# Field-by-map tiles of 2 x 64 with the maps in PSUM, and split remainders on GpSimd, in a three-layer feature-interaction tower

## The diff under test

Tiles of layers 1 and 2 are now 2 fields by 64 maps. The map operand is the same for all 20 tiles: ScalarE writes it once into PSUM (`hb`), into both halves of the partitions, and the trip through `h_rows` is gone. The field operand `xa` has 20 tiles instead of 5, in one buffer, loaded piece by piece after the layer-2 products of the chunk before. Products are instructions of 2 or 3 tiles. Of 47 tiles 27 are split: 12 in each of layers 1 and 2, with lows on GpSimd, and 3 in layer 0, with products in PSUM (`zd`) and lows on VectorE. Between layers 1 and 2 of a chunk stands layer 0 of the next one. GpSimd does four lows, eight gathers, four lows, two gathers per chunk. The MLP runs per 256 samples instead of 128.

```diff
-SPLIT_OPS = ((1,), (0, 1), (0, 1))
-PLAIN_OPS = ((0,), (2, 3, 4), (2, 3, 4))
-ORDER = ((0, 1), (2, 0, 3, 1, 4), (2, 0, 3, 1, 4))
-PLAIN_RING, SPLIT_RING, ACC_RING = 4, 2, 4
+P1, P2, P3 = Op("pool", 0, 3), Op("pool", 3, 3), Op("pool", 6, 3)
+P4 = Op("pool", 9, 3)
+F1, F2, F3 = Op("plain", 12, 3), Op("plain", 15, 3), Op("plain", 18, 2)
+D0 = Op("dve", 0, 3)
+FA, FB = Op("plain", 3, 2), Op("plain", 5, 2)
...
+PRODUCTS = ((D0, FA, FB), (P1, F1, P2, F2, P3, F3, P4), (P1, F1, P2, F2, P3, F3, P4))
+MATMULS = ((FA, FB, D0), (F1, P1, F2, P2, F3, P3, P4), (F1, P1, F2, P2, F3, P3, P4))
...
+PLAIN_RING, POOL_RING, SPLIT_RING, ACC_RING = 3, 2, 4, 2
...
-        xa = sb("xa", [P, 2, QI, N])
-        hb = [sb(f"hb{n}", [P, RJ, N]) for n in (1, 2)]
+        xa = sb("xa", [P, TILES, N])
+        zp = sb("zp", [P, PLAIN_RING, 3, N])
+        zs = sb("zs", [P, POOL_RING, 3, N])
+        zh = sb("zh", [P, SPLIT_RING, 3, N], F32R)
+        zl = sb("zl", [P, SPLIT_RING, 3, N], F32R)
...
+        hb = [ps(f"hb{n}", [P, N]) for n in (1, 2)]
+        zd = ps("zd", [P, 3, N])
...
+            def load_xa(c, op):
+                sp.dma_start(xa[:, op.tile0:op.tile0 + op.tiles],
+                             window(x_rows[c, op.tile0:op.tile0 + 1], [[TILES * N, 2], [0, H], [1, op.tiles * N]])
+                             ).then_inc(xa_loaded[op], 16)
...
+                if c + 1 < CHUNKS:
+                    for op in PRODUCTS[2]:
+                        product_done(2, c, op)
+                        load_xa(c + 1, op)
...
+            def low(layer, c, op):
+                n, slot = POOL_NO[layer, c, op], SPLIT_NO[layer, c, op] % SPLIT_RING
+                pool.wait_ge(high_ready, SPLIT_NO[layer, c, op] + 1)
+                nc.gpsimd.tensor_tensor(zl[:, slot, 0:op.tiles], zs[:, n % POOL_RING, 0:op.tiles],
+                                        zh[:, slot, 0:op.tiles].bitcast(F32), ALU.subtract).then_inc(pool_low, 1)
...
+            for c in range(CHUNKS):
+                for op in PRODUCTS[1]:
+                    if op.kind == "pool":
+                        low(1, c, op)
+                if c + 3 < CHUNKS:
+                    gather(c + 3, range(FIRST_GATHERS))
+                for op in PRODUCTS[2]:
+                    if op.kind == "pool":
+                        low(2, c, op)
+                if c + 3 < CHUNKS:
+                    gather(c + 3, range(FIRST_GATHERS, GATHERS))
...
+                return (xa[:, op.tile0:op.tile0 + op.tiles, :],
+                        hb[layer - 1][:].unsqueeze(1).to_broadcast([P, op.tiles, N]))
...
+                elif op.kind == "pool":
+                    n = POOL_NO[layer, c, op]
+                    if n >= POOL_RING:
+                        dve.wait_ge(pool_low, n - POOL_RING + 1)
+                    nc.vector.tensor_tensor(zs[0:rows, n % POOL_RING, 0:op.tiles], a, b, ALU.mult).then_inc(split_product, 1)
...
+            for c in range(CHUNKS):
+                layer12(1, c)
+                if c + 1 < CHUNKS:
+                    layer0(c + 1)
+                if c >= 1:
...
+                    sums(c - 1)
+                layer12(2, c)
...
-                relu(hst[rows, :], src[rows, :], layer).then_inc(h_copied, 1)
-                act.wait_ge(h_copied, n + 1)
-                act.dma_start(h_rows[layer][x.g, x.k], hst[rows, :]).then_inc(h_stored[layer], 16)
+                relu(hb[layer][low_rows, :], src, rows, layer)
+                relu(hb[layer][high_rows, :], src, rows, layer).then_inc(hb_ready[layer], 1)
```

More of the change, by code:

```diff
@@ L88, in count_before @@
[L88 to L102, removed]
@@ L105, in split_no, with __init__ @@
[L105 to L110, removed]
+BATCH_CHUNKS = 8
+NB = BATCH_CHUNKS * B
+BATCHES = CHUNKS // BATCH_CHUNKS
+STORES = 4
+FIRST_GATHERS = 8
+class Op:
+    def __init__(self, kind, tile0, tiles):
+        self.kind, self.tile0, self.tiles = kind, tile0, tiles
+P1, P2, P3 = Op("pool", 0, 3), Op("pool", 3, 3), Op("pool", 6, 3)
@@ new lines @@
+P4 = Op("pool", 9, 3)
+F1, F2, F3 = Op("plain", 12, 3), Op("plain", 15, 3), Op("plain", 18, 2)
+D0 = Op("dve", 0, 3)
+FA, FB = Op("plain", 3, 2), Op("plain", 5, 2)
+OPS = ((D0, FA, FB), (P1, P2, P3, P4, F1, F2, F3), (P1, P2, P3, P4, F1, F2, F3))
+L0_UV = {D0: (1, 1), FA: (0, 0), FB: (0, 2)}
+PRODUCTS = ((D0, FA, FB), (P1, F1, P2, F2, P3, F3, P4), (P1, F1, P2, F2, P3, F3, P4))
+MATMULS = ((FA, FB, D0), (F1, P1, F2, P2, F3, P3, P4), (F1, P1, F2, P2, F3, P3, P4))
+SPLITS = [sum(op.tiles for op in ops if op.kind != "plain") for ops in OPS]
@@ new lines, with numbered @@
+PLAINS = [sum(op.tiles for op in ops if op.kind == "plain") for ops in OPS]
+SPLIT_AT = (0, SPLITS[0], SPLITS[0] + SPLITS[1])
+LAYERS = [(0, 0)]
+for _c in range(CHUNKS):
+    LAYERS += [(1, _c)] + ([(0, _c + 1)] if _c + 1 < CHUNKS else []) + [(2, _c)]
+LAYER_NO = {layer: n for n, layer in enumerate(LAYERS)}
+def numbered(orders, kinds):
+    places = {}
+    for layer, c in LAYERS:
+        for op in orders[layer]:
+            if op.kind in kinds:
+                places[layer, c, op] = len(places)
+    return places
@@ L113, in build @@
+PLAIN_NO = numbered(PRODUCTS, ("plain",))
+SPLIT_NO = numbered(PRODUCTS, ("pool", "dve"))
+POOL_NO = numbered(PRODUCTS, ("pool",))
+DVE_NO = numbered(PRODUCTS, ("dve",))
+USED_NO = numbered(MATMULS, ("plain", "pool", "dve"))
+PLAIN_OP = {n: key for key, n in PLAIN_NO.items()}
+SPLIT_OP = {n: key for key, n in SPLIT_NO.items()}
+PLAIN_RING, POOL_RING, SPLIT_RING, ACC_RING = 3, 2, 4, 2
 def build(nc, io):
@@ L245, in hb_of, with rows_of @@
[L245 to L255, removed]
+        def rows_of(layer):
+            return ROWS0 if layer == 0 else P
+        raw = [flat(zs[0:ROWS0, 0])[:, 0:SPLITS[0] * S], zp[:, 1:3].rearrange("p r t n -> p (r t n)")[:, 0:SPLITS[1] * S],
+               wt12[:, 0:SPLITS[2] * S]]
@@ L258, in _ @@
+        w0b = flat(zs[0:ROWS0, 1])[:, 0:(SPLITS[0] + PLAINS[0]) * S]
+        MLP = [(wt1, "wt1"), (wt1d[:], "wt1d"), (wt2, "wt2"), (wt3[:], "wt3"), (bt1[:], "bt1"), (bt2[:], "bt2"),
+               (dense, "dense")]
+        MLP_STEP = {BATCH_CHUNKS * (m + 1) + 1: m for m in range(BATCHES - 1)}
+        PIECES = T1 + T2 + 1
         @block.sync
         def _(sp):
[L260 to L262 removed]
@@ L286, in used @@
[L286 to L310, removed]
-                    load_hb(2, n2)
@@ L313, in _, with product_done @@
-            c0, c1 = Chunk(0, 0), Chunk(0, 1)
-            sp.dma_start(ids[:], io["ids"][0]).then_inc(ids0_loaded, 16)
-            sp.dma_start(raw[0], flat(io["w0a"][:, TILES0[0]:])).then_inc(w_loaded[0], 16)
-            sp.dma_start(flat(wp0[:]), flat(io["w0a"][:, 0:TILES0[0]])).then_inc(w_loaded[0], 16)
+            def product_done(layer, c, op):
+                if op.kind == "plain":
+                    sp.wait_ge(plain_ready, PLAIN_NO[layer, c, op] + 1)
+                else:
+                    sp.wait_ge(split_product, SPLIT_NO[layer, c, op] + 1)
@@ new lines, in store_x, with load_l0 @@
+            def store_x(c):
+                sp.wait_ge(xt_copied, c + 1)
+                for start, half, es in ((0, 0, E), (0, 1, E), (FP, 0, 3), (FP, 1, 2)):
+                    row = start + half * GATHERS // 2
+                    sp.dma_start(window(x_rows[c, row:row + 1], [[B, HALF], [GATHERS * N, es], [1, B]]),
+                                 xt[:, c % 2, half, 0:es]).then_inc(x_stored[c % 2], 16)
+            def load_l0(c):
+                sp.wait_ge(x_stored[c % 2], STORES * 16 * (c // 2 + 1))
+                for r in range(ROT):
+                    sp.dma_start(lx[FP * r:FP * (r + 1)],
+                                 window(x_rows[c], [[N, FP], [FAR * N, 2], [1, N]])).then_inc(l0_loaded, 16)
+                    sp.dma_start(ly[FP * r:FP * (r + 1)],
+                                 window(x_rows[c, r:r + 1], [[N, FP], [ROT * N, 4], [1, N]])).then_inc(l0_loaded, 16)
@@ L331, in _ @@
+            store_x(0)
+            load_l0(0)
+            for op in PRODUCTS[1]:
+                load_xa(0, op)
+            store_x(1)
+            for op in PRODUCTS[0]:
+                product_done(0, 0, op)
+            load_l0(1)
             sp.wait_ge(w_low, 3)
             for dst, name in MLP:
-                sp.dma_start(dst[:] if dst is not dense else dst, io[name]).then_inc(mlp_loaded, 16)
-            with sp.Fori(0, GROUPS - 1) as g:
-                for j in range(1, K + 1):
-                    step(loop_step(g, j), loop_step(g, j + 1))
@@ L351, in gather @@
-            def gather():
-                for k in range(K):
-                    for m in range(GATHERS):
-                        nc.gpsimd.indirect_dma_start(
-                            xg[:, k, m, :], None, io["table"],
-                            bass.IndirectOffsetOnAxis(index[:, k, m:m + 1].bitcast(U32), 0)
-                        ).then_inc(gathered[k], 16)
+            def gather(c, some):
+                if c >= K:
+                    pool.wait_ge(x_transposed, c - K + 1)
```

(272 more changed lines are left out.)

484 lines of the change are left out of this document (95 added, 389 removed).

## The program it belongs to

```python
    for i, S in enumerate([128, 128, 128]):
        Wr = Ws[i].reshape(39, h.shape[1], S)
        out = jax.nn.relu(jnp.einsum('bfd,bgd,fgs->bsd', x, h, Wr) + bs[i][None, :, None])
        if i != 2:
            h, direct = (out[:, :64], out[:, 64:])
        else:
            direct = out
        outs.append(direct)
    z = jnp.sum(jnp.concatenate(outs, axis=1), axis=-1)
...
    h = jnp.concatenate([z, dense_ctx], axis=1)
    h = jnp.maximum(h @ W_top1 + b_top1, 0.0)
    h = jnp.maximum(h @ W_top2 + b_top2, 0.0)
    y = h @ W_top3
```

## Where the time went without the edit

| what | value |
|---|---|
| time, median of 3 runs | 1398.63 us (1397.13 to 1402.18) |
| span of the profiled execution | 1397.1 us |
| TensorE matmul busy | 1279.7 us, 92% |
| VectorE busy | 1231.7 us, 88% |
| ScalarE busy | 425.8 us, 30% |
| GpSimd busy | 547.8 us, 39% |
| chain that ended last | VectorE 55%, issue 18%, DMA 16%, TensorE 7% |
| DMA queue of SyncE | 160.92 MB, 53.8% of 16 engines' span |

### One profiled run, no edit

The page is one execution under the profiler, slowest core; times in us unless marked ns, Lnnn a source line. Parts: engine busy times, 40 slices in busy tenths (PEclk is TensorE's granted clock), DMA queues, the critical chain, the costliest instruction groups (busy, mean ns, idle before and its releaser), DMA issues.

```text
span 1397.1 us, 12753 instructions
## 1 busy us (share of the span) xinstructions
PE 1279.7 (92%) x4032; PEld 730.8 (52%) x4032; DVE 1231.7 (88%) x582; ACT 425.8 (30%) x412; POOL 547.8 (39%) x341
## 2 busy tenths in 40 slices
PE   0589999999999999999999999999999999899997
PEld 0245555555555555565555555556545555456555
DVE  0588899898999989899998989989898998989994
ACT  0232333233223323333332322333322332333221
POOL 7628810487007840088303880058600783000000
PEclk9899999999999999999999999999999999999998
DMA  5758765557765555676655676555677655567410
GB/s 124 168 145 178 155 126 106 126 116 146 149 144 115 110 136 116 144 155 117 124 118 123 135 155 142 104 124 115 138 144 150 117 107 136 111 144 152 105 34 1
DMA packets 110342, 176.56 MB, mean 126 GB/s; under 512 B 48126, under 2 KB 53478, under 8 KB 102135
## 3 DMA queue, kind: packets, MB, share of 16 engines
q1 hardware_dynamic: 59269, 160.92, 53.8%
q10 hardware_dynamic: 40594, 12.67, 4.4%
q0 software_dynamic: 10464, 2.79, 2.4%
HBM read 163.66 MB, written 12.65 MB: 126 GB/s over the span
## 4 chain that ended last, share of the span: by engine, by line
DVE 55%; issue 18%; DMA 16%; PE 7%; POOL 1%; DVEq 1%; ACT 1%; SPq 0%; ACTq 0%; POOLq 0%
DVE zl L424 21%; DVE zp L409 19%; DVE zs L418 15%; DMA xa<-x_rows 14%; PE acc L538 5%; POOL xg L354 1%; DMA xg<-in_table,index 1%; DMA hb<-x_rows 1%; PE h_ps L559 1%; DVE sum L430 1%; DMA hb<-h_rows 0%; ACT zh L627 0%; PE h_ps L551 0%; PE h_ps L549 0%; SPq L276 0%
## 5 line engine op out<-in xcount | busy, mean ns | idle before, releaser
L538 PE MATMUL acc<-zp,wp 128*128 128x512 f32 (+1 forms) x1792 | 806.1, 597 | 22.2 <-DVE zp L409 22.2
L354 POOL DMA_INDIRECT xg<-in_table,index x320 | 533.8, 1668 | 599.5 <-issue 517.6
L538 PEld LDWEIGHTS acc<-zp,wp 128*128 128x128 f32 (+1 forms) x1792 | 337.4, 191 | 391.1 <-issue 352.7
L627 ACT CAST zh<-zs 128x2048 fp32r<-128x2048 f32 (+1 forms) x160 | 290.6, 1817 | 761.4 <-DVE zs L418 721.8
L538 PE MATMUL acc<-zh,ws 128*128 128x512 f32 (+1 forms) x1216 | 449.7, 430 | 48.0 <-DVE zl L424 47.7
L409 DVE TENSOR_TENSOR zp<-xa,hb 128x2048 f32<-128x2048 f32 x189 | 431.5, 2283 | 0.0
L418 DVE TENSOR_TENSOR zs<-xa,hb 128x2048 f32<-128x2048 f32 x126 | 288.1, 2286 | 92.0 <-DMA xa<-x_rows 87.8
L424 DVE TENSOR_TENSOR zl<-zs,zh 128x2048 fp32r<-128x2048 f32 (+1 forms) x160 | 348.5, 2178 | 3.2 <-ACT zh L627 3.1
L538 PEld LDWEIGHTS acc<-zh,ws 128*128 128x128 f32 (+1 forms) x1216 | 229.0, 188 | 162.1 <-DVE zl L424 95.6
L538 PE MATMUL acc<-zl,ws 128*128 128x512 f32 (+1 forms) x608 | 238.5, 392 | 0.0
L538 PEld LDWEIGHTS acc<-zl,ws 128*128 128x128 f32 (+1 forms) x608 | 114.7, 189 | 41.8 <-issue 23.2
(11 more groups left out here) (29 smaller groups left out, 121.2 us busy)
## 6 DMA issues: line engine op xcount, KB each, us to landing
hb<-h_rows SPq DMA_DIRECT2D x63, 1024.0 KB
xa<-x_rows SPq DMA_DIRECT2D x160, 256.0 KB, 9.6
ly<-x_rows SPq DMA_DIRECT2D x93, 320.0 KB
lx<-x_rows SPq DMA_DIRECT2D x93, 160.0 KB
h_rows<-hst ACTq DMA_DIRECT2D x64, 128.0 KB, 2.3
xg<-in_table,index POOLq DMA_INDIRECT x320, 6.8
x_rows<-xt ACTq DMA_DIRECT2D x64, 40.0 KB, 1.6
wp<-in_w SPq DMA_DIRECT2D x2, 768.0 KB, 12.0
```

Source lines behind the costliest of these rows:

```text
L354: nc.gpsimd.indirect_dma_start(xg[:, k, m, :], None, io["table"], bass.IndirectOffsetOnAxis(index[:, k, m:m + 1].bitcast(U32), 0)).then_in ...
L538: last = nc.tensor.matmul(out, w, z, start=(first and n == 0), stop=(final and n == len(passes) - 1))
L627: nc.scalar.copy(zh[0:rows, slot, 0:tiles], zs[0:rows, slot, 0:tiles]).then_inc(high_ready, 1)
```

## Expected

GpSimd was taken as the likely limit: 32 x 28.2 (lows and blocking) + 29 x 12.5 (gathers) = 1265 us, plus some 50 us before TensorE fills and 20 us at the end, gave 1335 us, between 1260 and 1425.

## On the chip

The changed kernel takes 3943.61 us (median of 4 runs, 3940.44 to 3945.67) beside 1400.41 us (1397.13 to 1403.21) for the kernel before: 2.81 times as long (95% interval 2.807 to 2.823). A chunk takes 120.4 us: layer 0's first product starts at 35.4 us for the first chunk and at 3766.8 us for the last, 31 chunks later.

A forecast was written before the change was run, and what follows sets the result against it.

The forecast's parts named there:

- the sentence on DMA: Loads over the DMA queue: about 6.7 MB a chunk, 31 us at the rate of the queue before; it should fit.
- GpSimd's costs: GpSimd's work per chunk: 8 x 3.4 + 10 x 1.25 = 39.7 us, above TensorE, so GpSimd becomes the likely limit.
- its blocking: GpSimd held up by layer 0, which still reads two SBUF inputs: about 1 us a chunk.
- A low: A 128x1536 low on GpSimd: 3.4 us, from 12 times the 128x128 select of 0.28 us.
- Gathers: Gathers on GpSimd: 1.25 us each, since most products now read one operand from PSUM.
- 39.7 + 1 forecast: GpSimd's chunk: 39.7 us of lows and gathers, plus about 1 us of blocking by layer 0.
- the MLP for TensorE: TensorE's chunk: 36.0 us for 20 plain and 27 split tiles, some 37.5 us with transposes and MLP.
- VectorE's work: VectorE's chunk: 16 instructions of two or three tiles, about 26 us, plus sums, near 30 us.
- The strongest way to slower: Lows and gathers block each other with layer-0 products, or single-buffered `xa` arrives late: 45 us a chunk, 1510 us; slower 0.19.
- The average of 31 us: DMA time a chunk for about 6.7 MB at the rate of the queue before.
- The ends: Time outside the chunk loop: some 50 us before TensorE fills and 20 us at the end.

## Looking back

### Why the prediction was wrong

The forecast was 1335 us, between 1260 and 1425, faster by 4 to 5%; the change made the kernel 2.81 times as slow (3943.61 us beside 1400.41 us).

**The step that failed is the sentence on DMA: its rate.** The forecast put the loads of the new kernel, of which the field operand `xa` is the most, at 6.7 MB a chunk and, at the rate of the queue before (160.92 MB in 53.8% of 16 engines' span), at 31 us, and said that this should fit. The bytes were right (224 MB in all, 7.0 MB a chunk with the rest of the queue). The rate was carried over from loads of another shape. Before, `xa` was read with 16 as the outermost dimension of its source and `hb` too; after, `xa` is read with 2, for the two halves of the partitions. The loads then ran at a DMA share of 0.13, two engines of 16, and 52 GB/s, so that 768 KB took 15.03 us and the 5 MB of fields of a chunk about 100 (6 x 15.03 + 10.09) of its 120.4 us. All engines waited for them, VectorE 2656 us in sum.

**The main cause of the measured time is that outermost dimension of 2.** When it was made 64, by issuing each load as two loads of 64 partitions, the same bytes from the same rows came at a share of 1.01 and 217 GB/s and the kernel took 1579.48 us: 2364 of the 2543 us added, or 93%, were gone. One load for all 128 partitions with 4 as its outermost dimension landed 768 KB every 7.53 us, half of 15.03 us (2448.65 us in all); with 16, at a share of 1.02 and 205 GB/s, the kernel took 1574.24 us. So the number and the size of the loads are not the cause either, and the rate that the forecast carried over, 214 GB/s, holds for these shapes. Rows that were shifted, with 2 kept outermost, left 3943.77 us, so the 64 reads of one row are not the cause.

The Trainium skill states this rule, on its page "DMA: Bandwidth & Descriptors" (Why a DMA increments its semaphore by 16 and not by 1): a DMA runs on the largest number of engines, up to 16, that divides the sizes of the slowest dimension of both its access patterns. By that rule a source of 2 x 64 and a tile of 128 partitions give two engines, and the runs with 2, 4 and 16 agree, with DMA shares of 0.13, 0.27 and 1.02. The diff showed the 2, and the forecast did not ask for it.

**GpSimd's costs were sized well, its blocking less so.** A low was forecast at 3.4 us from a 128x128 select taken 12 times; it took 3.42 us, though the select is another operation with one operand less, so that the hit is in part luck. Gathers were forecast at 1.25 us once VectorE reads an operand from PSUM; they took 0.94 + 0.30 us, and 2.20 us before the change. Layer 0's products, with both operands in SBUF, were to cost GpSimd about 1 us a chunk. With `xa` loaded for the first chunk only, and later chunks multiplied by its fields, no load of `xa` is in the way; four lows beside layer 0 then took 15.42 us instead of 13.88 and one gather 1.76 us instead of 0.95, 2.3 us together. VectorE paid as well: a product of layer 0 with three tiles took 3.39 us in that chunk instead of 1.75. A chunk took 42.6 us there, beside 39.7 + 1 forecast. Every eighth chunk, in whose step the MLP runs, took 50.1 us, which makes 43.55 us on average; the forecast counted the MLP for TensorE and not in GpSimd's sum. VectorE's work was counted low too, at 16 products a chunk and near 30 us: the change has 17 products, a low and two sums, and VectorE was busy for 1083.1 us in all, 33.8 us a chunk. It did not set the pace.

The page "SBUF — State Buffer" of the Trainium skill (Who interferes with whom) says that a VectorE instruction with two SBUF inputs contends with a GpSimd instruction that reads SBUF. These rows agree.

**Even with all engines on the loads, the change does not pay here.** The strongest way to slower that the forecast named was 45 us a chunk and 1510 us, through blocking by layer 0 or through single-buffered `xa` that arrives late. With each load of `xa` in two halves it came about: 46.5 us a chunk and 1579.48 us, 1.13 times the kernel before (1.1245 to 1.1355). Over the same eight chunks a chunk took 46.93 us with reloading and 43.55 us without. The average of 31 us hid that these loads can start only behind the layer-2 products of the chunk before. The trace with the loads in halves shows it:

```profile
749.59 0.45 SPq L222
750.03 0.04 issue
750.07 17.81 DMA xa<-x_rows
...
767.91 1.77 DVE zs L333
```

In the chain of waits of that kernel (start us, us, what) a load issued at 749.59 us, as soon as VectorE had used the old piece that it overwrites, lands only at 767.88 us, when its product starts: it stood in a queue that was already moving 217 GB/s. The ends were forecast too short as well, at 70 us: with the loads in halves 39.9 us pass before the first product, and from the first product of the last layer 0 to the end 96.5 us, 50 us more than the pace of one chunk, 90 us in all. An estimate from these figures for the change without any cost of reloading is 32 x 43.55 + 90, about 1480 us, with GpSimd's blocking, the MLP and the ends; by it the change would lie above the range of the forecast and above the kernel before even then.

**What stays open.** Whether a second buffer of `xa` would give back the 3.4 us a chunk that reloading costs was not tried, so the single buffer as its cause is argued from the chain of waits and not shown. Nor was a layer 0 with one operand in PSUM, which would show what of the 2.3 us is blocking by SBUF reads. Why the chunk with the MLP takes 7.5 us longer was not taken apart.

### What to carry to other kernels

A rate read from a queue holds for the shape of its transfers, not for its bytes: before you divide megabytes by a rate, read the outermost dimension of each new source, and keep it a multiple of 16 (here 2 outermost gave 52 GB/s, 4 gave 105, 16 gave 205 and 64 gave 217; destinations had 128 or 64 partitions outermost throughout, so no run here tests theirs). The sign in a profile is a chain that lies on one load while the DMA share stays at a small fraction with a meaning, such as 2/16, and an issue in the queue that takes as long as the transfer. And where a buffer has one copy, cost its loads against the part of the step in which they may run, not against the whole step.

### What the runs showed of the hardware

- With few engines each one was faster, where the number of engines is read from the DMA share: 52 GB/s on two is 26 GB/s for each and 105 GB/s on four is 26 too, but 217 GB/s at a share of 1.01 is 13.6 GB/s for each of 16. So going from 2 to 16 engines gave 4.2 times, not 8. What holds the 16 back no run here tells.
- A load that is confined to few engines holds up the issuing queue: seven issues took 76 us of SyncE's queue, and small stores of `xt` behind them (40 KB) landed after 11.5 us, beside 2.4 us on the same queue with the loads in halves and 1.6 us on ScalarE's queue before.
- TensorE's granted clock fell while it waited for loads: 0.61 from 1998 to 2028 us, when it was busy for 7.39 of 30 us, and 0.69 over the span, beside 0.990 before. It moved between two levels: 1.00 (2.4 GHz) from 2012 to 2016 us, in and behind a run of matmuls, and 0.50 (1.2 GHz) from 2020 to 2024 us, when TensorE stood idle. Its matmuls took longer for it (1558.1 us busy, beside 1281.2 us for the same matmuls with `xa` loaded once), but PE is only 4% of the chain.
